# Half of the V' products as rows in fp32r, moved into place by DMA

### What is the reference?

```python
x = x + xattn(layernorm(x), ctx, ctx, Wq, Wk, Wv, Wo, bo, mask)   # 16 heads of 64
x = x + ffn(layernorm(x), w_gate, w_up, w_down)                   # ternary weights, int8 activations
...
dots = jnp.einsum('bhid,bhjd->bhij', qh, kh) * SCALE
dots = jnp.where(mask[:, None, None, :], mask_value, dots)
dots = jnp.where(causal[None, None, :, :], mask_value, dots)
attn = jax.nn.softmax(dots, axis=-1)
out = jnp.einsum('bhij,bhjd->bhid', attn, vh)
...
return out @ Wo + bo
```

### What does the change do?

V' of keys 0 to 31 of the four batches of a period is made as 128 rows (batch and key) by 512 columns, in four units (one for each quarter of the heads) of three fp32r steps with a split of the context and of N into high and low parts. ScalarE copies each unit into a tile of rows, and 16 DMAs of 64 KB a period move the 32 rows of each batch to the partitions of their quarter of the heads. These units run at the end of the period before their own. Keys 32 to 63 stay four tiled fp32 units. The first four K' units move into the place of the other four tiled units. The order of the context's columns changes so that 128 columns hold keys 0 to 31 of four batches. The split of the context's low part goes from VectorE to GpSimd, a period earlier; N is split once, in the first period.

```diff
+        n_hi = sb("n_hi", [P, 2, HP, D], F32R)
+        n_lo = sb("n_lo", [P, 2, HP, D], F32R)
...
+        v_rows = [sb(f"v_rows{i}", [P, QB, D]) for i in range(QB)]
...
-        V_UNITS = K_UNITS = 8
+        V_UNITS, K_UNITS = QB, 8
...
+            def move_rows(n, h4):
+
+                if n:
+                    sp.wait_ge(attn_ready, n)
+                sp.wait_ge(rows_evac, QB * n + h4 + 1)
+                for b in range(QB):
+                    sp.dma_start(vp[h4 * R:(h4 + 1) * R, b, 0, :, :],
+                                 v_rows[h4][b * R:(b + 1) * R, :, :]).then_inc(vp_moved[h4], 16)
+
...
+                if live(n):
+                    move_rows(n, 0)
+                    if r == 1 and g + 2 < GROUPS:
+                        load_ctx(g + 2)
+                    for h4 in range(1, QB):
+                        move_rows(n, h4)
                 if live(n) and r == 1 and g + 3 < GROUPS:
                     load_x(g + 3)
-                if live(n) and r == 1 and g + 2 < GROUPS:
-                    load_ctx(g + 2)
...
-            def v_unit(n, u, dst):
-
-                par, col = n // 2 % 2, (n % 2 * 2 * QB + u) * R
+            def heads_of(w, h4):
+                return w[:, h4 % 2, QB * (h4 // 2):QB * (h4 // 2) + QB, :].rearrange("p a e -> p (a e)")
+
+            def v_tiles(n, b, dst):
+
+                col = (n % 2 * 4 + 2) * P // 2 + b * R
                 for h4 in range(QB):
-                    t = mm(dst[h4 * R:(h4 + 1) * R, :], ct[par][:, col:col + R],
-                           n_w[:, h4 % 2, QB * (h4 // 2):QB * (h4 // 2) + QB, :].rearrange("p a e -> p (a e)"),
+                    t = mm(dst[h4 * R:(h4 + 1) * R, :], ct[n // 2 % 2][:, col:col + R], heads_of(n_w, h4),
                            start=True, stop=True)
                 t.then_inc(v_ready, 1)
 
+            def v_row_unit(n, h4, dst):
+
+                par, cols = n // 2 % 2, slice(n % 2 * 2 * P, n % 2 * 2 * P + P)
+                hi, lo = heads_of(n_hi, h4), heads_of(n_lo, h4)
+                mm(dst, ct_hi[par][:, cols], hi, start=True, stop=False)
+                mm(dst, ct_lo[par][:, cols], hi, start=False, stop=False)
+                mm(dst, ct_hi[par][:, cols], lo, start=False, stop=True).then_inc(rows_ready, 1)
 
...
+            def fill_v(n, b):
+                if not live(n):
                     return
-                if i == 0:
+                if b == 0:
                     pe.wait_ge(biased, 2 * n + 1)
-                elif i == 2:
+                    pe.wait_ge(ctx_loaded[n // 2 % 2], 16 * (n // 4 + 1))
+                elif b == 2:
                     pe.wait_ge(biased, 2 * n + 2)
-                elif i >= 4:
-                    wait_copied(n, i - 4)
-                elif i == 3 and n:
-                    wait_copied(n - 1, fills(n - 1) - 1)
-                if i == 0:
-                    pe.wait_ge(ctx_loaded[n // 2 % 2], 16 * (n // 4 + 1))
-                if i < V_UNITS:
-                    v_unit(n, i, banks[i % 4])
+                elif b == 3 and n:
+                    pe.wait_ge(rows_evac, QB * n + 4)
+                v_tiles(n, b, banks[b])
+
...
+            def fill_rows(n, h4):
...
+                if n == 0:
+                    pe.wait_ge(n_lo_done, h4 + 1)
+                if n < 1:
+                    pe.wait_ge(v_evac, h4 + 1)
+                elif makes_k(n - 1):
...
+                    pe.wait_ge(k_evac, H + K_UNITS * (n - 1) + h4 + 5)
...
+                    pe.wait_ge(v_evac, V_UNITS * (n - 1) + h4 + 1)
+                v_row_unit(n, h4, banks[h4])
...
                 pe.wait_ge(v_evac, V_UNITS * n + V_UNITS)
+                for h4 in range(QB):
+                    pe.wait_ge(vp_moved[h4], 16 * QB * (n + 1))
...
-                fill(n, 0)
-                fill(n, 1)
-                fill(n, 2)
-                fill(n, 3)
-                fill(n, 4)
-                fill(n, 5)
-                fill(n, 6)
-                fill(n, 7)
+                fill_v(n, 0)
+                fill_v(n, 1)
+                fill_v(n, 2)
+                fill_v(n, 3)
+                if n == 0:
+                    for h4 in range(QB):
+                        fill_rows(0, h4)
+                fill_k(n, 0)
+                fill_k(n, 1)
+                fill_k(n, 2)
+                fill_k(n, 3)
                 if n == 0:
                     sum_n()
                 if live(n, 1):
                     transpose_xq(n - 1)
-                fill(n, 8)
+                fill_k(n, 4)
...
-                fill(n, 9)
-                fill(n, 10)
+                fill_k(n, 5)
+                fill_k(n, 6)
                 if live(n):
                     prob_transposes(n, 0)
-                fill(n, 11)
+                fill_k(n, 7)
                 if live(n, 1):
                     gate_up(n - 1, 1)
                 if live(n):
                     prob_transposes(n, 1)
-                fill(n, 12)
-                fill(n, 13)
-                fill(n, 14)
-                fill(n, 15)
+                fill_rows(n + 1, 0)
+                fill_rows(n + 1, 1)
+                fill_rows(n + 1, 2)
+                fill_rows(n + 1, 3)
                 if live(n):
                     prob_transposes(n, 2)
                 if live(n):
...
+            def round_n(k):
+                act.wait_ge(n_done, k + 1)
+                part = slice(4 * (k // 2), 4 * (k // 2) + 4)
+                copy(flat(n_hi[:, k % 2, part, :]), flat(n_w[:, k % 2, part, :])).then_inc(n_hi_done, 1)
+
+            def take_v(n, b):
+                if live(n):
+                    act.wait_ge(v_ready, V_UNITS * n + b + 1)
                     if n:
                         act.wait_ge(attn_ready, n)
-                    copy(flat(vp[:, i // 2, i % 2, :, :]), banks[i % 4]).then_inc(v_evac, 1)
-                else:
-                    u = i - V_UNITS
-                    take_k((n // 2 + 1) % 2, 8 * (n % 2) + u, H + K_UNITS * n + u + 1, i % 4)
+                    copy(flat(vp[:, b, 1, :, :]), banks[b]).then_inc(v_evac, 1)
+
...
+            def take_rows(n, h4):
+                if live(n):
+                    act.wait_ge(rows_ready, QB * n + h4 + 1)
+                    if n:
+                        act.wait_ge(vp_moved[h4], 16 * QB * n)
+                    copy(flat(v_rows[h4][:, :, :]), banks[h4]).then_inc(rows_evac, 1)
 
...
+                take_rows(n + 1, 0)
+                if live(n) and n % 2 == 1 and n // 2 + 2 < GROUPS:
+                    round_ctx(n // 2 + 2)
+                take_rows(n + 1, 1)
+                take_rows(n + 1, 2)
+                take_rows(n + 1, 3)
...
-                    split_ctx(n // 2 + 1)
...
+            def split_ctx(g):
+                pool.wait_ge(cthi_ready, g + 1)
+                p.tensor_tensor(ct_lo[g % 2][:], ct[g % 2][:], ct_hi[g % 2][:].bitcast(F32), ALU.subtract).then_inc(ctlo_ready, 1)
+
+            def split_n(k):
+                pool.wait_ge(n_hi_done, k + 1)
+                part = (slice(None), k % 2, slice(4 * (k // 2), 4 * (k // 2) + 4), slice(None))
+                p.tensor_tensor(n_lo[part], n_w[part], n_hi[part].bitcast(F32), ALU.subtract).then_inc(n_lo_done, 1)
+
...
+                if n == 0:
+                    for k in range(4):
+                        split_n(k)
+                if n == 0:
+                    split_ctx(1)
...
+                if n % 2 == 1 and live(n) and g + 2 < GROUPS:
+                    split_ctx(g + 2)
```

More of the change, by code:

```diff
@@ L148, in build @@
             "const_set", "absum_done", "mean_ready", "mean_done", "tern_step"))
-        m_ready, m_hi_done, m_lo_done, n_ready, n_done = (sem(n) for n in (
-            "m_ready", "m_hi_done", "m_lo_done", "n_ready", "n_done"))
+        m_ready, m_hi_done, m_lo_done, n_ready, n_done, n_hi_done, n_lo_done = (sem(n) for n in (
+            "m_ready", "m_hi_done", "m_lo_done", "n_ready", "n_done", "n_hi_done", "n_lo_done"))
         nsum_ready, nsum_done = sem("nsum_ready"), sem("nsum_done")
@@ L158, in build @@
         late_ready = sem("late_ready")
+        rows_ready, rows_evac = sem("rows_ready"), sem("rows_evac")
+        vp_moved = [sem(f"vp_moved{i}") for i in range(QB)]
         cthi_ready, xnt_evac, k_evac, v_evac, pt_evac, xqt_evac, exp_done, tanh_done = (sem(n) for n in (
@@ L178, in build @@
         makes_k = lambda n: live(n) and n // 2 + 1 < GROUPS
-        fills = lambda n: 0 if not live(n) else V_UNITS + (K_UNITS if makes_k(n) else 0)
         def ln1_pairs(n):
@@ L324, in mean_weights @@
                 mm(ps_g[:, 0:3], ones_sb, f_sum, start=True, stop=True).then_inc(mean_ready, 1)
-            def fill(n, i):
-                if i >= fills(n):
+            def fill_v(n, b):
+                if not live(n):
                     return
-                if i == 0:
+                if b == 0:
                     pe.wait_ge(biased, 2 * n + 1)
-                elif i == 2:
+                    pe.wait_ge(ctx_loaded[n // 2 % 2], 16 * (n // 4 + 1))
+                elif b == 2:
```

(98 more changed lines are left out.)

### Where does the old version spend its time?

One profiled execution on the slowest core, in us unless ns is written; L12 is line 12 of the kernel. 1 busy time (PEld: TensorE's weight loads), 2 busy tenths in 40 slices (PEclk: granted clock), 3 DMA queues, 4 the chain that ended last, 5 costly groups with the idle time before them and its releaser, 6 DMA issues.

```text
span 724.4 us, 19666 instructions
## 1 busy us (share of the span) xinstructions
PE 693.6 (96%) x7922; PEld 418.6 (58%) x7954; DVE 575.1 (79%) x1440; ACT 495.4 (68%) x874; POOL 325.6 (45%) x324
## 2 busy tenths in 40 slices
PE   6999999999999999999999999999999999999862
PEld 5466555566565556656555665655566565566431
DVE  4677888888887888878788887978888887877873
ACT  4658766676876667687676678667767866766551
POOL 0335464363546446344634535453553455444431
PEclk9999999999999999999999999999999999999995
DMA  7000121211112111010201102130210212021111
GB/s 256 30 17 18 22 67 25 45 38 23 52 24 67 17 52 38 23 53 23 68 17 52 38 16 59 24 67 16 53 38 17 60 24 52 17 38 23 24 23 29
DMA packets 48346, 29.76 MB, mean 41 GB/s; under 512 B 36480, under 2 KB 40832, under 8 KB 48256
## 3 DMA queue, kind: packets, MB, share of 16 engines
q1 hardware_dynamic: 48256, 28.51, 17.0%
HBM read 15.91 MB, written 4.19 MB: 28 GB/s over the span
## 4 chain that ended last, share of the span: by engine, by line
PE 92%; issue 3%; DMA 1%; POOL 1%; DVE 1%; SPq 0%; ACT 0%; POOLq 0%; another core or an unknown queue 0%; DVEq 0%
PE ps_up L283 15%; PE ps_up L373 8%; PE ps_kv L283 7%; PE ps_low L283 7%; PE ps_a L393 7%; PE ps_b L462 6%; PE ps_up L276 4%; PE ps_up L277 4%; PE ps_up L275 4%; PE ps_a L397 4%; PE ps_low L381 4%; PE ps_u L449 2%; PE ps_low L277 2%; PE ps_kv L276 2%; PE ps_kv L275 2%
## 5 line engine op out<-in xcount | busy, mean ns | idle before, releaser
L512 ACT ACTIVATE vp<-ps_up 128x512 f32<-128x512 f32 x128 | 73.9, 600 | 138.7 <-PE ps_up L283 138.7
L924 POOL TENSOR_TENSOR hid_b<-hid,neg_round 128x512 bf16<-128x512 f32 x64 | 65.2, 1040 | 176.0 <-ACT hid L512 176.0
L939 POOL TENSOR_TENSOR prob_up<-prob_up,row_rec 128x512 f32<-128x512 f32 x64 | 65.9, 1050 | 139.0 <-DVE row_rec L757 139.0
L283 PE MATMUL ps_up<-n_w,ct 128*32 128x512 f32 x1024 | 121.6, 592 | 0.6 <-DVE prob_up L735 0.6
L927 POOL TENSOR_TENSOR prob_up<-prob_up,row_max 128x1024 f32<-128x1024 f32 x32 | 61.2, 1914 | 55.4 <-DVE row_max L742 55.4
L512 ACT ACTIVATE kp<-ps_up 128x512 f32<-128x512 f32 x120 | 71.8, 598 | 15.2 <-PE ps_up L277 12.0
L735 DVE TENSOR_TENSOR prob_up<-ps_up,bias_up 128x1024 f32<-128x1024 f32 x32 | 39.2, 1225 | 48.3 <-PE ps_up L373 48.2
L393 PEld LDWEIGHTS ps_a<-vp,prob_t 128*32 128x32 f32 x2048 | 57.1, 110 | 19.5 <-issue 18.5
L283 PE MATMUL ps_low<-n_w,ct 128*32 128x512 f32 x512 | 66.7, 592 | 0.0
L283 PE MATMUL ps_kv<-n_w,ct 128*32 128x512 f32 x512 | 66.7, 592 | 0.0
L283 PEld LDWEIGHTS ps_up<-n_w,ct 128*32 128x32 f32 x1024 | 32.5, 110 | 58.9 <-issue 57.4
(11 more groups left out here) (164 smaller groups left out, 1584.4 us busy)
## 6 DMA issues: line engine op xcount, KB each, us to landing
ct<-in_ctx_t SPq DMA_DIRECT2D x16, 256.0 KB, 2.6
x_in<-in_x SPq DMA_DIRECT2D x16, 256.0 KB, 3.1
x_res<-in_x SPq DMA_DIRECT2D x16, 256.0 KB, 3.4
out<-x SPq DMA_DIRECT2D x32, 128.0 KB, 1.7
hid_t<-hid_b SPq DMA_TRANSPOSE x64, 3.2
kp<-in_wk SPq DMA_DIRECT2D x2, 256.0 KB, 3.8
kp<-in_wq SPq DMA_DIRECT2D x2, 256.0 KB, 4.7
kp<-in_wv SPq DMA_DIRECT2D x1, 512.0 KB, 5.7
```

Source lines behind the costliest of these rows:

```text
L283: t = mm(dst[h4 * R:(h4 + 1) * R, :], ct[par][:, col:col + R], n_w[:, h4 % 2, QB * (h4 // 2):QB * (h4 // 2) + QB, :].rearrange("p a e -> p ...
L512: copy = lambda dst, src, **kw: nc.scalar.activation(dst, src, ACT.Copy, **kw)
L924: p.tensor_tensor(hid_b[:, c, :], hid[:, c, :], neg_round[:].broadcast_to([P, F]), ALU.add).then_inc(hb_ready, 1)
L939: p.tensor_tensor(prob_up[:, half, :, :], prob_up[:, half, :, :], rows(row_rec[:, 0, :], H, R), ALU.mult).then_inc(normed, 1)
```

### How long did it take before?

| | before |
|---|---|
| median of 3 runs | 725.0 us (724.53 to 725.5) |
| the profiled execution | 726.21 us, its span 724.4 us |
| PE (TensorE) | 693.6 us busy, 96% |
| DVE (VectorE) | 575.1 us, 79% |
| ACT (ScalarE) | 495.4 us, 68% |
| POOL (GpSimd) | 325.6 us, 45% |
| chain that ended last | PE 92%, issue 3%, DMA 1% |
| DMA | 29.76 MB, mean 41 GB/s |
| mean granted clock of TensorE | 0.988 |

### What happened to the run time?

Change in run time: -1.5%.

The changed kernel takes 715.04 us (713.52 to 716.0, 4 runs) beside 725.25 us for the kernel before (724.53 to 725.66, 4 runs): a ratio of 0.9845, 95% interval 0.9829 to 0.9861. The spans of the two profiled executions are 713.3 and 724.4 us, 11.1 us apart.

A forecast was written before the change was run, and what follows sets the result against it. The prediction took TensorE, busy for 96% of the span, to bound the kernel. Units save 20.5 us, type changes cost 2.9 us, leaving 17.6 us; with 6 us of end waits, 725.0 - 17.6 + 6 gives about 713 us, between 706 and 721 us.

The forecast's parts named there:

- TensorE's own sequence: Whole kernel: TensorE busy 96% of the span, so a change is worth what it takes out there, unless new waits open.
- The gain of a period: Four of eight tiled fp32 units become three fp32r steps each: 0.16 us for each of 128 units, 20.5 us.
- the second term: One more change from fp32 to fp32r per period: first step 0.32 us instead of 0.23 us, 2.9 us in all.
- The moves: Row moves between partitions each period: 1 MB overlapping should need about 10 us of a 21 us period.
- strongest way to the other side: 16 moves land serially, 1.5 us each: period 24 us, TensorE waits for V', about 800 us; slower by over 0.2%: 0.11.
- The softmax: Middle period: first half of probabilities normalised 1.4 us before its transposes, slack against 0.55 us gained, so it fits.
- the ends: Last two periods: no key units fill the gap, four tiled units (3.4 us) vanish or move; 3 us waiting each, 6 us.
- a later start of the first period: First period: its later start was taken as hidden, with no cost in the sum.
- the prediction's terms: At the ends: 0.55 us gained per period, 6 us waiting in the last two, the first period's later start hidden.

### Why was the prediction right, and where it missed?

The prediction was 713 us, between 706 and 721 us; the kernel took 715.04 us beside 725.25 us before.

**The main cause.** TensorE's own sequence became shorter, and little else moved the middle of the kernel. A tiled fp32 unit occupies TensorE for 0.86 us, three fp32r steps 0.70 us. With the row units in fp32, but the same rows, place and moves, a unit occupied 0.86 us again and the kernel took 733.12 us, beside 715.04 us with the fp32r steps. By the Trainium skill (FP8 and Floating Point Precision, TensorE Precision Notes) a true fp32 product goes through the array in 4 passes; the trace agrees as far as it can be read: 0.86 us would be four passes of 0.215 us, beside 0.233 us for a whole fp32r step. The rows count two instructions for an fp32 product, so the four passes themselves are not shown.

**The gain of a period.** The prediction took 0.16 us for each of four units, less 0.09 us for one more change from fp32 to fp32r: 0.55 us. The 29 middle periods gained 16.27 us, 0.56 us each, with TensorE busy in all of their 599.03 us. The size of the second term came out, its reason did not, and that is luck. With the row units in fp32 a middle period has no more such changes than before, and it still took 0.07 us more than before. From there the fp32r steps gained 18.18 us, 0.157 us for each of 116 units, with the added change already in it. The first fp32r step behind the transposes takes 0.32 us instead of 0.23 us, but the transposes ahead of it hold TensorE for 0.36 us instead of the 0.43 us ahead of an fp32 unit, so the change costs about 0.02 us here. What else in the new order takes the 0.07 us stays open.

**The moves.** The prediction estimated 10 us for the 16 moves of a period and called them hidden; its strongest way to the other side had them land one after another, 1.5 us each, and the kernel take 800 us. In the period shown below, the moves are issued within 10.88 us, and a move lands 2.0 us after its issue (median of all), in a period of 20.7 us. With the moves left out after the first period, the middle stretch took 599.02 us instead of 599.03 us.

The queue of a middle period: transposes, then moves, then the store.

```profile
319.99 2.54 SPq L251 DMA_TRANSPOSE hid_t<-hid_b  x2
322.90 10.88 SPq L239 DMA_DIRECT2D vp<-v_rows  x16
333.82 0.58 SPq L231 DMA_DIRECT2D out<-x  x1
```

**The softmax.** The prediction had 1.4 us between the normalising of the first half of the probabilities and their transposes, and 0.55 us gained. In the middle the softmax fits behind the shorter work, as forecast: in the changed kernel the first half is normalised at about 352.57, half of 2.06 us after 351.54, the transposes start at 353.43, 0.86 us later, and no middle period waits. The normalising in the changed kernel:

```profile
351.54 2.06 POOL L1013 TENSOR_TENSOR prob_up<-prob_up,row_rec 128x512 f32<-128x512 f32 x2 [3.93 <-DVE row_rec L818]
```

With less work at the end of the period, too, the softmax is not the next limit: with one fp32r step fewer in each row unit (688.52 us) TensorE waited in 14 of the 29 middle periods, before the scores, for ScalarE's copy of the second row unit, which stands behind the rounding of the context.

**The step that missed: the ends.** The prediction spread the gain over all 32 periods (17.6 us) and took 6 us off for waits in the last two, 3 us each; a later start of the first period it took as hidden. The first period has no gain at all: it makes the row units of two periods and takes 22.85 us instead of 20.97 us, with 0.73 us of idle time in either kernel, so this is work, which nothing hides. In each of the last two periods TensorE waits about 3.86 us before the probabilities are transposed, 1.65 us for VectorE and 2.21 us for GpSimd. The last but one was idle for 18.05 - 16.12 = 1.93 us before and is idle for 20.74 - 16.88 = 3.86 us now; it also carries the row units of the last, behind the wait, and lost 2.69 us. In the last period with its tail the idle time rose from 20.23 to 22.70 us, and 0.65 us were lost; with the tiled units put back in the last period alone its idle time was 20.23 us again, so these waits come from the units that are missing there. The ends cost 5.2 us together; by the prediction's terms they cost 6 - 3 x 0.55 = 4.35 us. The first period came out 2.43 us worse than these terms (0.55 us gained forecast, 1.88 us lost), the last two 1.56 us better (4.9 us lost forecast, 3.34 us measured). So the sum, 11.6 us forecast and 11.1 us measured on the span (16.27 us in the middle less 5.2 us at the ends; 10.2 us between the medians), came out near in part by luck, since these two errors stand against each other.

The waits of TensorE in the last two periods of the kernel after:

```profile
658.80 0.52 PE L469 MATMUL ps_a<-id_sb,xq 128*128 128x128 f32 x2 [1.65 <-DVE xq L857]
662.64 0.95 PE L502 MATMUL ps_b<-id_sb,prob_up 128*128 128x128 f32 x4 [2.21 <-POOL prob_up L1013]
...
679.52 0.52 PE L469 MATMUL ps_a<-id_sb,xq 128*128 128x128 f32 x2 [1.64 <-DVE xq L857]
683.35 1.12 PE L502 MATMUL ps_b<-id_sb,prob_up 128*128 128x128 f32 x4 [2.21 <-POOL prob_up L1013]
```

**What the prediction did not have: the clock at the end.** Behind these waits TensorE's granted clock falls, for most of the next 3.8 us, to its lower level of 1.2 GHz: 0.56 in the 1.76 us from 662.64 and 0.54 in the 2.02 us after them. In the kernel before the same period ran at 1.00. With the moves left out, the same sequence on TensorE stayed at 1.00 there and took 19.56 us, 1.18 us less than in the changed kernel. So a wait can also cost what comes after it, though no run changed these waits alone. The Trainium skill (TensorE: Matmul & The Clock Gate, HAM oscillation — how this bites in real kernels) tells of a matmul kernel whose waits for DMA throttle the engine again. The changed kernel agrees at its end (0.56 behind the waits); the execution with the moves left out does not at the same place (1.00 behind the same waits).

### What carries over to other kernels?

Where one engine has no idle time, price a change by the distance between the starts of its instructions. Take a change of type together with what stands before it: here the first fp32r step took 0.09 us more and the transposes ahead of it 0.07 us less. Then price the ends by themselves: a unit moved one period ahead appears twice in the first period, and is missing as a filler in the last ones. The moves by DMA, with most of a period to land, cost nothing here, but look at their queue's issue time as well as at their landing.

### What had not been expected of the hardware

- Leaving out 32.5 MB of moves from SBUF to SBUF (496 of the 512 moves of 64 KB) changed a stretch of 599.03 us by 0.01 us.
- The same waits of 1.65 and 2.21 us are followed by a lower clock at once in one execution (0.56 in the changed kernel) and not in another (1.00 in the 5.23 us behind them with the moves left out). There the low clock came in the last period instead: 0.52 in the 8.90 us from 682.40, and the last period with the tail took 46.89 us instead of 44.25 us. The runs of that kernel go with their mean granted clock: 712.88 and 714.02 us at 0.984, 716.86 and 716.91 us at 0.980 and 0.979. It fits that the place of the low clock makes these 4 us, but it was not shown.
- In the period shown the queue issues a move of 64 KB every 0.68 us (16 in 10.88 us), so the number of moves, more than the 2.0 us that one takes to land, sets when the last one is done.
